# A two-layer network on one core: work placed in quarter ticks instead of whole ticks

**Profiler page.** The page is one execution under the profiler, slowest core; times in us unless marked ns, Lnnn a source line. Parts: engine busy times, 40 slices in busy tenths (PEclk is TensorE's granted clock), DMA queues, the critical chain, the costliest instruction groups (busy, mean ns, idle before and its releaser), DMA issues.

```text
span 2025.9 us, 74372 instructions
## 1 busy us (share of the span) xinstructions
PE 1832.2 (90%) x29791; PEld 1258.9 (62%) x29791; DVE 1456.5 (72%) x3040; ACT 1203.1 (59%) x2845; POOL 1006.3 (50%) x3190
## 2 busy tenths in 40 slices
PE   6869999999999999999999999999999999999875
PEld 3525566666666666666666666666666666666653
DVE  5867767777777777777777777777777777777455
ACT  4636666656666666656666666656665666666521
POOL 1002235555555555555555555555555555555542
PEclk8979999999999999999999999999999999999975
DMA  7311111111111111111111111111111111111000
GB/s 205 90 27 33 38 37 39 41 44 42 42 38 47 39 45 38 44 40 44 42 39 45 41 43 36 47 39 44 40 42 41 44 42 38 47 39 28 18 26 20
DMA packets 138224, 89.78 MB, mean 44 GB/s; under 512 B 19748, under 2 KB 137560, under 8 KB 137880
## 3 DMA queue, kind: packets, MB, share of 16 engines
q1 hardware_dynamic: 137880, 85.03, 15.6%
HBM read 29.67 MB, written 16.78 MB: 23 GB/s over the span
## 4 chain that ended last, share of the span: by engine, by line
PE 61%; DVE 20%; issue 6%; POOL 6%; ACT 4%; SPq 1%; DMA 1%; DVEq 0%; POOLq 0%; ACTq 0%
PE gen_bank L734 11%; DVE nmax L1252 9%; PE gen_bank L832 9%; PE value_bank L696 8%; PE score_bank L654 8%; PE max_banks L682 7%; PE gate_bank L728 4%; PE gen_bank L550 3%; DVE stats L1175 3%; PE gate_bank L712 3%; POOL mixed L1531 2%; ACT probs L965 2%; PE gen_bank L789 2%; PE gen_bank L748 1%; DVE x2r L1238 1%
## 5 line engine op out<-in xcount | busy, mean ns | idle before, releaser
L1252 DVE TENSOR_REDUCE nmax<-max_banks 128x2 f32<-128x1024 f32 x512 | 623.9, 1219 | 228.1 <-PE max_banks L684 225.9
L965 ACT ACTIVATE probs<-score_bank 128x512 f32<-128x512 f32 x1024 | 593.8, 596 | 323.3 <-PE score_bank L654 321.6
L654 PE MATMUL score_bank<-qaug,kaug 98*128 98x512 bf16 x1024 | 379.6, 385 | 3.3 <-ACT probs L965 2.0
L696 PE MATMUL value_bank<-probs,vaug 128*32 128x128 f32 x8192 | 330.8, 279 | 0.0
L696 PEld LDWEIGHTS value_bank<-probs,vaug 128*32 128x32 f32 x8192 | 192.9, 109 | 162.8 <-issue 114.5
L1528 POOL TENSOR_TENSOR diff<-gates 128x16 f32<-128x16 f32 x472 | 109.5, 232 | 295.8 <-ACT gates L970 289.5
L734 PE MATMUL gen_bank<-w2T,hT 128*128 128x256 f32 x1024 | 248.9, 386 | 0.0
L682 PE MATMUL max_banks<-kaug,qaug 64*128 64x512 bf16 x512 | 200.9, 392 | 35.6 <-DVE nmax L1252 28.4
L734 PEld LDWEIGHTS gen_bank<-w2T,hT 128*128 128x128 f32 x1024 | 189.6, 190 | 35.6 <-issue 13.8
L728 PE MATMUL gate_bank<-hseq,ghT 128*32 128x16 f32 x11328 | 172.2, 183 | 37.3 <-POOL hseq L1533 37.3
L728 PEld LDWEIGHTS gate_bank<-hseq,ghT 128*32 128x32 f32 x11328 | 160.2, 112 | 66.7 <-POOL hseq L1533 65.2
(11 more groups left out here) (232 smaller groups left out, 3001.4 us busy)
## 6 DMA issues: line engine op xcount, KB each, us to landing
qstage<-qpiece SPq DMA_DIRECT2D x384, 64.0 KB
lowstage<-qpiece SPq DMA_DIRECT2D x192, 64.0 KB
xt<-in_L_attn_x SPq DMA_DIRECT2D x64, 128.0 KB
xk<-in_L_attn_x SPq DMA_DIRECT2D x16, 512.0 KB, 6.4
residual<-x2s SPq DMA_DIRECT2D x64, 128.0 KB
x2f<-residual SPq DMA_DIRECT2D x64, 128.0 KB
out<-x SPq DMA_DIRECT2D x64, 128.0 KB
raw<-in_L_ffn_W SPq DMA_DIRECT2D x2, 1024.0 KB, 9.7
```

What stands on the lines that cost most here:

```text
L654: pe.matmul(score_bank[t % 2][:, :], kaug[0:AUG, 4 * r + u, tt * P:(tt + 1) * P], qaug[:, r, u, :, :].rearrange("p h s -> p (h s)"), start ...
L696: last = pe.matmul(value_bank[32 * g:32 * g + 32, :].rearrange("p (k t) -> p k t", k=HG)[:, :, uv * BLOCK_POS:(uv + 1) * BLOCK_POS], vaug[ ...
L965: act.activation(probs[:, t % 4, :], score_bank[t % 2][:, :], ACT.Exp).then_inc(exp_done, 1)
L1252: dve.tensor_reduce(nmax[:, (r + lead) % 2, at:at + 3:2], max_banks[:, :, :], AX_X, ALU.max, negate=True).then_inc(max_taken, 1)
```

**Starting point.**

- time, median of 3: 2026.48 us
- the profiled execution: its time, its span: 2027.62 us, 2025.9 us
- granted TensorE clock, mean: 0.971
- TensorE matmul busy: 1832.2 us (90%)
- TensorE weight load busy: 1258.9 us (62%)
- VectorE busy: 1456.5 us (72%)
- ScalarE busy: 1203.1 us (59%)
- GpSimd busy: 1006.3 us (50%)

**Reference program.**

```python
# x: 16 x 512 x 256 f32; 16 query heads of 16, one shared key and value head
x = ln(x + attention(x))                       # softmax(q k^T * scale) v, w_out
x = ln(x + gelu(x @ tern(W1).T + b1) @ tern(W2).T + b2)      # 256 -> 1024 -> 256
# third block: inner norm, a state space scan, a recurrence over positions, then a projection
xn = ln(x) * norm_g + norm_b
states = A_pow * cumsum((xn @ B_w.T + B_b) / max(A_pow, 1e-8))
ssm = states @ C_w.T + C_b
for xt in ssm:                                 # 512 steps, h is 16 x 128
    cat = concat(xt, h)
    ff1, ff2 = tanh(cat @ ff1_w.T + ff1_b), tanh(cat @ ff2_w.T + ff2_b)
    t = sigmoid((cat @ ta_w.T + ta_b) * 0.1 + cat @ tb_w.T + tb_b)
    h = ff1 * (1 - t) + t * ff2
x = ln(x + (x + hs @ out_w.T + out_b))
x = ln(x + quantised(x) @ quantised(weight).T + bias)        # 6-bit values, blocks of 32
```

**Change tried.** A tick has four slots, and the tables give slots (64 to a tile's time). On TensorE, ScalarE and GpSimd the first two slots of a tick stand ahead of its recurrence step (on TensorE ahead of the odd tick's values, step and maxima as well) and the last two behind; on VectorE all four stand behind the `nmax` reduction. The second feed-forward layer is eight separately placed matmuls instead of four pairs, gelu's two halves of four activations have a slot each, and GpSimd computes the outer and the inner norm's factor in two visits. The input part of the recurrence takes a slot too. Nothing is computed otherwise.

```diff
-PE_AT = dict(XT=4, INPUT=1, Q=0, OUT=5, OT=2, ATT=3, PROJ=6, TURNX=9, B=10, X1T=10, NM=12, FFN1A=14, FFN1B=14, TURND=18, LAST=19, F2A=15, F2B=15, F2C=18, F2D=18)
-ACT_AT = dict(XT=4, OT=2, Q=0, ATT=5, Q8=14, TURNX=8, X1T=9, FFN1=13, TURND=18)
-DVE_AT = dict(Q=0, X2R=2, X3R=7, X2=5, OT=3, X3=13, QUANT=15, XN=9, ORDER=10, LN1=7, X1=9, BS=11, SCAN=15, X1P=12, NM=12, X4R=21, X4=27)
-POOL_AT = dict(LN2=1, LN3=13, PIECES=0, X2S=9, QIN=13, XD=13, X3B=15, LN1=8, X1B=14, LN4=21)
+PE_AT = dict(XT=23, INPUT=4, Q=0, OUT=27, OT=12, ATT=20, PROJ=23, TURNX=32, B=45, X1T=48, NM=49, FFN1A=56, FFN1B=62, TURND=76, LAST=79, F2_0=64, F2_1=64, F2_2=64, F2_3=64, F2_4=67, F2_5=70, F2_6=71, F2_7=71)
+ACT_AT = dict(XT=23, OT=1, Q=0, ATT=17, Q8=62, TURNX=30, X1T=49, TURND=71, GELUA=57, GELUB=59)
+DVE_AT = dict(Q=1, X2R=10, X3R=29, X2=18, OT=14, X3=62, QUANT=62, XN=25, ORDER=37, LN1=27, X1=43, BS=45, SCAN=60, X1P=49, NM=52, X4R=86, X4=105)
+POOL_AT = dict(LN2=11, LN3=50, PIECES=0, X2S=19, QIN=54, XD=63, X3B=60, LN1=39, X1B=63, LN4=89, LNI=18)
...
-    def tile_at(table, name, kind, n, t):
+    def tile_at(table, name, kind, n, at):
-        late, tick = divmod(table[name], TICKS)
+        late, slot = divmod(table[name], SLOTS)
...
-                    if t == PE_AT["INPUT"] and live(n + LEAD["REC"]):
-                        input_part(n + LEAD["REC"])
+                    general(n, range(4 * t, 4 * t + 2))
                     if t % 2:
...
                         max_pair(*divmod(z + 1, TICKS))
-                    general(n, t)
+                    general(n, range(4 * t + 2, 4 * t + 4))
...
-            def second_layer(lo, hi):
-                for f in range(lo, hi):
-                    last = pe.matmul(gen_bank[0][:, 0:D], hT[:, f, :], w2T[:, f, :], start=(f == 0), stop=(f == FT - 1), skip_group_check=True)
-                return last
+            def second_layer(f):
+                return pe.matmul(gen_bank[0][:, 0:D], hT[:, f, :], w2T[:, f, :], start=(f == 0), stop=(f == FT - 1), skip_group_check=True)
...
# in the tail
-                    late = [q for q in range(4) if PE_AT["F2" + "ABCD"[q]] >= TICKS]
-                    second_layer(2 * late[0], FT).then_inc(filled[0], 1)
+                    pe.wait_ge(emptied[0], use(0, "F2_0", TILES - 1))
+                    for f in range(FT):
+                        if PE_AT[f"F2_{f}"] >= SLOTS:
+                            last = second_layer(f)
+                    last.then_inc(filled[0], 1)
...
# ScalarE
+                        for half, (name, slot) in enumerate((("FFN1A", "GELUA"), ("FFN1B", "GELUB"))):
+                            m = mine(slot, "FFN")
...
+                    work(range(4 * t, 4 * t + 2))
                     m = n + LEAD["REC"]
                     if live(m) and t % 2:
...
                         act.activation(gates[:, :], gate_bank[:, k * GW:(k + 1) * GW], ACT.Tanh).then_inc(tanh_done, 1)
-                    m = mine("FFN1", "FFN")
-                    if m is not None:
-                        for half, name in enumerate(("FFN1A", "FFN1B")):
...
+                    work(range(4 * t + 2, 4 * t + 4))
...
# GpSimd
-            def both_factors(m):
+            def outer_factor(m):
...
                 pool.tensor_tensor(inv, veps[:, LN2:LN2 + 1], neg_half[:, :], ALU.pow).then_inc(ln_rstd[LN2], 1)
+            def inner_factor(m):
+                at = 6 * m
+                var, inv = meanvar[:, LN2, 1:2], rstd[:, LN2:LN2 + 1]
                 pool.wait_ge(ln_rstd[LN2], m + 1)
```

More of the change, by code:

```diff
@@ L18 @@
 TICKS = 16
+SLOTS = 4 * TICKS
 STEPS = 8
@@ L79, in times_of_uses @@
             for m in range(TILES):
-                tick = PE_AT[name] + TICKS * (m - LEAD[kind])
+                slot = PE_AT[name] + SLOTS * (m - LEAD[kind])
                 if kind in "XQ" and m < LEAD[kind]:
-                    tick = TICKS * (m - TILES)
-                if tick < TICKS * END:
-                    times.append((tick, order, name, m))
+                    slot = SLOTS * (m - TILES)
+                if slot < SLOTS * END or name == "F2_0":
+                    times.append((slot, order, name, m))
         return sorted(times)
@@ L749, in turn_tile, with mine @@
                     return last
-                for q, name in enumerate(("F2A", "F2B", "F2C", "F2D")):
-                    m = mine(name, "FFN")
+                for at in slots:
+                    def mine(name, kind):
+                        return tile_at(PE_AT, name, kind, n, at)
+                    m = mine("INPUT", "REC")
                     if m is not None:
[L754 to L760, removed]
@@ L761, in general @@
-                m = mine("TURND", "OUT")
-                if m is not None:
[L763 to L822, removed]
-                for half, name in enumerate(("FFN1A", "FFN1B")):
-                    m = mine(name, "FFN")
-                    if m is not None:
[L826 to L835, removed]
@@ new lines, in general @@
+                    m = mine("TURND", "OUT")
+                    if m is not None:
+                        pe.wait_ge(emptied[1], use(1, "TURND", m))
+                        pe.wait_ge(xd_ready, m + 1)
+                        turn_tile(g1, xd).then_inc(filled[1], 1)
+                    m = mine("LAST", "OUT")
+                    if m is not None:
+                        pe.wait_ge(emptied[1], use(1, "LAST", m))
+                        pe.wait_ge(emptied[1], use(1, "TURND", m) + 1)
+                        for k in range(KT):
+                            last = pe.matmul(g1[:, 0:D], xdT[:, k, :], wdT[:, k, :], start=(k == 0), stop=(k == KT - 1))
+                        last.then_inc(filled[1], 1)
@@ new lines, in general @@
+                    m = mine("XT", "X")
+                    if m is not None:
+                        turn_x(m)
+                    m = mine("Q", "Q")
+                    if m is not None:
+                        make_queries(m)
+                    m = mine("OUT", "OUT")
+                    if m is not None:
+                        pe.wait_ge(emptied[1], use(1, "OUT", m))
+                        pe.wait_ge(h_done, STEPS * (m + 1))
+                        pe.matmul(g1[:, 0:D], hseq[:, m % 2, :, :], owT[:, :], start=True, stop=True).then_inc(filled[1], 1)
@@ new lines, in general @@
+                    m = mine("OT", "FFN")
+                    if m is not None:
+                        wait(pe, emptied[0], use(0, "OT", m))
+                        pe.wait_ge(values_out, m + 1)
+                        for k in range(HG):
+                            last = pe.transpose(g0[:, k * P:(k + 1) * P], oT[:, k, :], ident[:, :])
+                        last.then_inc(filled[0], 1)
+                    m = mine("ATT", "FFN")
+                    if m is not None:
+                        pe.wait_ge(emptied[0], use(0, "ATT", m))
+                        turn_tile(g0, att).then_inc(filled[0], 1)
@@ new lines, in general @@
+                    m = mine("PROJ", "FFN")
+                    if m is not None:
+                        pe.wait_ge(emptied[0], use(0, "PROJ", m))
+                        for k in range(KT):
+                            last = pe.matmul(g0[:, 0:D], attT[:, k, :], woT[:, k, :], start=(k == 0), stop=(k == KT - 1))
+                        last.then_inc(filled[0], 1)
+                    m = mine("TURNX", "SSM")
+                    if m is not None:
+                        pe.wait_ge(emptied[1], use(1, "TURNX", m))
+                        pe.wait_ge(ln_done[LNI], m + 1)
+                        turn_tile(g1, xn).then_inc(filled[1], 1)
@@ new lines, in general @@
+                    m = mine("B", "SSM")
+                    if m is not None:
+                        pe.wait_ge(emptied[1], use(1, "B", m))
+                        pe.wait_ge(emptied[1], use(1, "TURNX", m) + 1)
+                        for k in range(KT):
+                            last = pe.matmul(g1[:, 0:P], bwgT[:, k, :], xnT[:, k, :], start=(k == 0), stop=(k == KT - 1))
+                        last.then_inc(filled[1], 1)
+                    m = mine("X1T", "FFN")
+                    if m is not None:
+                        pe.wait_ge(emptied[0], use(0, "X1T", m))
+                        pe.wait_ge(ln_done[LN1], m + 1)
+                        turn_tile(g0, x1).then_inc(filled[0], 1)
@@ new lines, in general @@
+                    m = mine("NM", "MAX")
+                    if m is not None:
+                        wait(pe, emptied[1], use(1, "NM", m))
+                        pe.wait_ge(max_taken, TICKS // 2 * (m + 1))
+                        pe.transpose(g1[0:16, 0:P], nmax[:, m % 2, :], ident[:, :]).then_inc(filled[1], 1)
+                    for half, name in enumerate(("FFN1A", "FFN1B")):
+                        m = mine(name, "FFN")
+                        if m is not None:
+                            pe.wait_ge(emptied[half], use(half, name, m))
+                            for piece in range(3):
```

(206 more changed lines are left out.)

176 lines of the change are left out of this document (14 added, 162 removed).

**After the run.** New time over old: 0.9535, so faster.

The kernel after takes 1931.49 us (median of 4 runs, 1929.5 to 1940.33), the kernel before 2027.38 us beside it (4 runs): a ratio of 0.9535, with a 95% interval of 0.9503 to 0.9566.

The account below looks back on a forecast made before the run. The prediction took TensorE to bound the steady stretch, busy 281.98 of 300 us. It summed 2026.5 - 44 - 5 + 10 = 1987 us, named some 2 us for the tail, and predicted 1988 us, range 1957 to 2026.

Parts of the forecast that it names:

- That TensorE bounds the tiles and the moves aim at its listed waits: Steady stretch: TensorE busy 281.98 of 300 us; its four largest waits (hseq, x2r, xnT, nmax) total 90.4 us.
- Taking hseq as unchanged: TensorE's waits for the recurrence's hseq, 31.7 us, were counted as neither won nor lost in the sum.
- 1.87 us from tanh to the next step: In the recurrence: the time from tanh to the next step, with the step itself at 0.38 us more.
- 20.8 us less the 10 us of nmax waits: xnT waits, 20.8 us, won by the later B product; nmax waits grow some 10 us, VectorE being nearly full.
- The transpose of the attention output, forecast at 23.4 us: Moved to tick 3, behind a score matmul and the xd transpose: the x2r waits, 23.4 us, counted as won.
- the rest, forecast at 5 us: TensorE's small waits: 5 us won in the sum.
- The way to a slower time: In-order waits standing earlier on ScalarE and GpSimd hold exps and tanhs back, 0.5 us a tile: 2057 us; slower 0.13.
- The tail's "some 2 us": The tail now runs all eight pieces of the second layer, costing some 2 us.

**Why the prediction was right in its direction and wrong in its size.**

The main cause: TensorE takes its matmuls in order, and two groups of work stood where it had to wait for them in every tile. With the inner norm's group (xn, its transpose, its copy, the B product) alone put back to its old places, the kernel after went from 1931.49 to 1992.14 us; with the transpose of the attention output alone put back, to 1957.02 us; with both, to 2017.46 us. The two make up 86.0 of the 95.9 us. That holds within the new order; the five runs in whole ticks that moved the inner norm's group early won 39 us at best, as other waits took the place of these.

- **That TensorE bounds the tiles and the moves aim at its listed waits** was right. The waits for x2r and xnT went, as forecast, and both came back when their group was put back.
- **"Taking hseq as unchanged"** is the step that failed first. The prediction named the chain itself (ScalarE stands idle for xn's transpose, so a tanh is late, so hseq is late) and then left its price out of the sum, since it took 1.87 us from tanh to the next step for the recurrence's normal pace. That was the tile's fifth step, a slow one: 1.92 us from tanh to the end of hseq (1021.33 to 1023.25), where the step in front of it took 1.16 us (1017.87 to 1019.03). Of the 0.76 us more, 0.72 lie in two GpSimd operations that ran beside VectorE's copies of the queries. One number that put ScalarE's copy of xn behind the tanh in the kernel before took the hseq waits between 200 and 1800 us from 29.5 to 1.8 us and the time from 2025.5 to 1996.98 us. In the kernel after they are 0.2 us. The late tanh and the slowed operations both count: with the late tanh alone (the inner norm's group put back in the kernel after, a step of 1.37 us) hseq waits were 9.1 us, with the slowed operations alone (the kernel after, where the fifth step takes 1.70 us, from 1023.21 to 1024.91) 0.2 us. These kernels differ in more than that, and no run moved the copies alone while the tanh was late.
- **What that did to the sum.** The forecast gave the inner norm's group 20.8 us less the 10 us of nmax waits, about 11 us. Put back alone it cost 60.6 us, nmax included, as its waits fell from 34.7 to 12.6 us with it: 50 of the some 57 us by which forecast and result differ. A part of that came by a path that the prediction did not name and that the kernel before does not have: behind the late step GpSimd's factor for the first block's norm is late, and TensorE's waits for x go from 10.5 to 23.5 us. The transpose of the attention output, forecast at 23.4 us, cost 25.5, and the rest, forecast at 5 us, is worth some 10.
- **The price of a wait** was the second miss, a smaller one. The sum used the idle time as listed: 23.4 us for x2r and 20.8 us for xnT. From start to start a wait for xnT cost 0.51 us where 0.35 us is listed, one for hseq 0.70 us where 0.51 us is, as the overlap with the matmul in front is lost as well. With the transpose of the attention output put back, each tile listed 0.37 us for x2r, and most tiles took 27.27 us instead of 26.83, 0.44 us more. The Trainium skill (Perfetto Trace Analysis, section "Tensor Engine Instruction (MATMUL, LD_WEIGHTS)") says that a matmul's end in a profile is estimated, not observed. By that rule idle time counted from such an end is an estimate too, and the trace agrees in that start to start gives more (0.51 against 0.35 us).
- **nmax waits growing by "some 10 us"** had the right sign and half the size (between 200 and 1800 us): 13.8 us listed became 34.7 us. VectorE is the next limit in these ticks, as the prediction said. In a whole-tick version, ordering the queries one tick earlier only turned the wait for them (32.4 us) into one for nmax (42.6 to 76.3 us), and the time went from 1991.62 to 1997.81 us.
- **A term that was missing**: the scores wait 17 times for the DMA that places the row maxima, 13.6 us in all, where the list of before shows no such wait. VectorE ends the split of the maxima 3.06 us ahead of the score that reads them (1002.67 and 1005.73), before 4.96 us (1027.01 and 1031.97), which leaves a late transfer less room and is the likely reason. The wait stays at 10.8 to 11.1 us where one group or both were put back, so it belongs to the rest of the new order; no run moved the split alone.
- **The way to a slower time** (waits standing earlier on ScalarE and GpSimd) did not come about: ScalarE waits 79.4 us for the xd transpose between 200 and 1800 us, yet TensorE waits for its exps only 1.0 us in that time. A wait of this kind is real, though, on VectorE: with the transpose of the attention output one whole tick later in a kernel of whole ticks that had the inner norm's group early, VectorE stood idle for it (1.72 us on the timeline) and the time was 2132.29 us.
- **The tail's "some 2 us"** fits: from the start of the last score to the end 115.3 us before (from 1910.6) and 118.4 us after (from 1812.4). The terms as listed add up to 1987.5 us, with the tail 1989.5; the forecast said 1988.
- **The finer grain** was not priced at all in the prediction. Whole ticks that aimed at the same waits gave 2132.29, 2024.26, 1991.62 and 1997.81 us in four runs, at best 36 us better than before; with the inner norm's group alone early it was 1986.48 us. In the best of the four, what stood in the way was an order that the kernel after does differently: GpSimd's two factors in one visit held a recurrence step back (13.1 us of hseq waits), and VectorE's order in ticks 6 to 12 cost 42.6 us for nmax and 32.4 us for the queries. Whether some other order in whole ticks would reach 1931 us stays open, as does how the last 10 us divide over the eight pieces, the gelu halves and the rest.

**What to carry to other kernels.**

Where engines take their work in order, an instruction put one step ahead of what it waits for delays all that stands behind it, so an idle engine off the critical path has to be read for what it holds back, not for its share. Price a wait on TensorE from start to start against the same pair of matmuls without a wait, and take a loop's length from several of its turns, not from the one that the chain of waits happens to show. A group moved away from one wait often meets the next: of the six runs here that moved work in the kernel before, one gained almost nothing (2024.26 us) and one lost 107 us to a new wait, and one step from 1991.62 us on only turned a wait into another.

**What the runs showed of the hardware.**

GpSimd's small operations of 0.22 us take up to 0.76 us while VectorE copies bf16 queries. VectorE and GpSimd on the timeline, first in the kernel after, then in the kernel before:

```profile
1023.66 0.69 DVE L1083 COPY qaug<-qstage 96x2048 bf16<-96x2048 bf16 x1
1023.69 0.74 POOL L1592 TENSOR_TENSOR total<-gates 128x16 f32<-128x16 f32 x1
```

```profile
1021.80 0.40 POOL L1529 TENSOR_TENSOR total<-gates 128x16 f32<-128x16 f32 x1
1022.16 0.69 DVE L1072 COPY qaug<-qstage 96x2048 bf16<-96x2048 bf16 x1
1022.16 0.76 POOL L1531 TENSOR_TENSOR mixed<-gates,diff 128x16 f32<-128x16 f32 x1
```

In the kernel before two operations of the fifth step were slowed, the sum beside the copy of qlow (1021.70 to 1022.12) and the mixing beside that of qaug: 0.40 and 0.76 us instead of 0.22 each. The Trainium skill (SBUF — State Buffer, section "SBUF: two separate sides") says that VectorE and GpSimd share a pair of ports: of a GpSimd instruction and a VectorE one in a 2-port mode or with two SBUF inputs, whichever starts first holds the pair for its whole length and blocks the other. The trace agrees in that the slowed operation ends just behind the copy (1024.43 against 1024.35 us); that the copy runs in such a mode no run here shows.

The granted clock fell behind TensorE's pauses: in the run of whole ticks with 2.05 us of idle time in each tile, from the transpose of the attention output one tick later, it was 0.95 on average over a stretch of 300 us, against 1.00, the upper level of 2.4 GHz, in the kernels before and after. Behind the pause that ended at 1023.93 us it was 0.51 and 0.50 from 1024.9 to 1028 us, the lower level of 1.2 GHz, and a step of the recurrence took 0.54 us there instead of 0.36 us.
